# Counts behind the numerators, a new order of the first loads, and products of constants in TensorE's waits

## The chip, the cores and the metric

One NeuronCore of a Trainium2 chip runs the whole block. Its engines are TensorE (PE, with its weight loads as PEld), VectorE (DVE), ScalarE (ACT), GpSimd (POOL) and SyncE (SP, which here only issues DMA). Each runs its own program in order, and they meet at semaphores. DMA is issued by SP and ACT into a queue each, and by GpSimd into a third. The metric is the device time of one execution, in microseconds; the median of the runs is compared.

## The reference

A transformer block on 2048 tokens (16 sequences of 128) of width 256:

```python
# linear attention with a gate, 16 heads of 16
q, gate = LN(x) @ Wq.T, sigmoid(LN(x) @ Wg.T + bg)
k, v    = split(ctx @ Wkv.T)
f(t)    = where(t > 0, t + 1, exp(t))
attn    = (f(q) @ (f(k).T @ v)) / (f(q) @ f(k).sum() + 1e-6)     # per head
x2      = x + tanh(g_xattn) * ((attn * gate) @ Wo.T)
# mixture of 16 experts of width 176, 2 of them per token, and one shared expert
s   = sigmoid(LN(x2) @ gate_w.T)        # 4 groups of 4; the best 2 groups stay
top = the 2 best experts of these, weights normed to a sum of 1
out = x2 + tanh(g_ffn) * (shared(LN(x2)) + sum over top of weight * expert(LN(x2)))
# shared, expert: silu(t @ w1) @ w2
```

## The kernel before

The 16 tiles of 128 tokens are worked in 8 pairs, numbered 0 to 7. A pair passes through: a norm of x (statistics on VectorE, the scale on GpSimd in `norm_scale`, L504, the product on ACT in `norm`, L626); a turn of the normed rows on TensorE (`transpose_first`, L1193, into the bank `ps_t`); the projection of the context to keys and values (`project`, L1202, or `project_split`, L1213); the projections to queries and gate; key and query features; the summary of a pair (`summarize`) with its mask (`mask_summary`, L845, on VectorE); numerators and denominators (`attend`, TensorE); the division (`divide`, L857, VectorE); a second turn, the gate, the output projection, the residual (`residual`, L882); a second norm, a third turn and the router's logits. The engines work on neighbouring pairs at the same time: while a pair is projected, the pair before it is divided and the one before that is normed a second time.

Pairs 0 and 1 use plain float32 products. From pair 2 on each operand is split into a high and a low part; ACT writes the high part (L661), GpSimd the low part (`low_part`, L529), and three products stand for one: `project_split` has twelve, six for each of the pair's two tiles.

Nothing plans the order: it is written out by hand for each engine, and a wait on one engine holds all that its program has behind it. The first loads are issued by SP and ACT, each into its own queue, at the top of their programs (L393 to L397, L617 to L624). SP's loop then loads the context and a part of the expert weights of pair i when the projection of pair i-1 is done (L413).

Routing goes by chunks of four tiles (two pairs). When a chunk's scores are there, VectorE finds the two experts of each token (`mask_groups`, `pick_expert`). TensorE counts with 0/1 products how many tokens before each one chose the same expert (`count_slots`, L1323), into a bank that is `ps_t` for chunks 0, 1 and 3. VectorE reads the counts (`read_places`, L957) and makes of them the row's place (`slots`, L962). GpSimd sends the rows to their experts' places with indirect DMAs (`send`, L561): once with the first expert's payload, and once more when these have landed and VectorE has written the second expert's payload (`second_payload`, L969). `step_of_pair` (L976) is VectorE's order in one pair; `middle`, `early` and `late` are places in it where routing of a chunk is put. GpSimd's order at the end of the pairs is

```python
            send(1, 0)
            send(0, 1, 0, 2)
            second_rstd(PAIRS - 2)
            send(0, 1, 2)
            second_rstd(PAIRS - 1)
            send(1, 1)
            send(0, 2)
```

where `second_rstd` is the scale of the second norm, that ACT waits for. Behind the pairs TensorE computes the shared expert, mixed with the last pair's work, and then runs the experts over tiles of 128 sent rows, 47 in all, each loaded by SP. SP starts these loads when all rows of chunks 0 to 2 have landed.

Of the kernel before, what the change touches and what calls it, by code (L numbers as in the profile page):

```python
# [26 lines left out]
P = 128  # L27
# [31 lines left out]
def moe_block_kernel(nc, x, ctxT, g_xattn, g_ffn, wqT, wgT, bg, wkvT, woT, gate_wT, w1, w2, sw1, sw2,  # L59
# [33 lines left out]
    with ExitStack() as ctx:  # L93
# [67 lines left out]
        dest = sb("dest", [P, TOPK * B])  # L161
        xnT = sb("xnT", [P, KC, TOK])
# [119 lines left out]
        s_cst = sem("consts_loaded")  # L282
        s_x0 = sem("x_first_loaded")
# [3 lines left out]
        s_wkv = sem("wkv_loaded")  # L287
# [7 lines left out]
        s_setup = sem("small_constants_ready")  # L295
        s_tanh = sem("tanh_gates_ready")
# [95 lines left out]
        def _(sp):  # L392
            sp.dma_start(ctx_sb[:, :, :], ctxT_v[:, :, 0:TOK]).then_inc(s_ctx, 16)  # L393
            sp.dma_start(wkv_sb[:, :, :], wkvT.rearrange("(k p) n -> p k n", p=P)).then_inc(s_wkv, 16)
            sp.dma_start(x_all[:, 2:6, :], x_v[:, 2:6, :]).then_inc(s_x, 16)
            sp.dma_start(wg_sb[:, :, :], wgT.rearrange("(k p) n -> p k n", p=P)).then_inc(s_wg, 16)
# [101 lines left out]
        def _(pool):  # L498
            nc.gpsimd.memset(minus_one[:, :], -1.0).then_inc(s_all_sent, 1)
            nc.gpsimd.memset(eps[:, :], LN_EPS)  # L500
            nc.gpsimd.memset(minus_half[:, :], -0.5).then_inc(s_half, 1)
            pool.wait_ge(s_half, 1)
# [29 lines left out]
            def split_weight(n):  # L532
                whole, hi, lo, loaded = ((wkv_sb, wkv_hi, wkv_lo, s_wkv), (wq_sb, wq_hi, wq_lo, s_wq),
                                         (wg_sb, wg_hi, wg_lo, s_wg))[n]
                pool.wait_ge(loaded, 16)
                high_part(whole[:, :, :], hi)
                pool.wait_ge(s_hi, n + 1)
                low_part(whole[:, :, :], hi, lo, s_w_lo)
# [77 lines left out]
        def _(act):  # L616
            act.dma_start(x_all[:, 0:2, :], x_v[:, 0:2, :]).then_inc(s_x0, 16)  # L617
            act.dma_start(cst[:, :], consts).then_inc(s_cst, 16)
            act.dma_start(wq_sb[:, :, :], wqT.rearrange("(k p) n -> p k n", p=P)).then_inc(s_wq, 16)
            act.dma_start(bg_sb[:, :], bg).then_inc(s_small, 16)  # L620
            act.dma_start(gates[:, 0:1], g_xattn.partition_broadcast(P)).then_inc(s_small, 16)
            act.dma_start(gates[:, 1:2], g_ffn.partition_broadcast(P)).then_inc(s_small, 16)
            act.dma_start(wo_sb[:, :, :], woT.rearrange("(k p) n -> p k n", p=P)).then_inc(s_wo, 16)
            act.dma_start(gw_sb[:, :, :], gate_wT.rearrange("(k p) n -> p k n", p=P)).then_inc(s_gw, 16)  # L624
# [26 lines left out]
            act.wait_ge(s_setup, 2)  # L651

# [34 lines left out]
            def back(i, first):  # L687
# [7 lines left out]
                if not first:  # L695
                    act.wait_ge(s_a, i)
# [116 lines left out]
        def _(dve):  # L813
# [162 lines left out]
            def step_of_pair(i, middle=None, early=None, late=None):  # L976
# [603 lines left out]
```

## Time and profile before

| | |
|---|---|
| runs | 242.36, 242.53, 243.3 us; median 242.53 |
| profiled execution | 243.38 us, of which its span is 241.5 |
| TensorE | 219.6 us busy, 91% of the span, 1336 products |
| VectorE | 146.3 us, 61% |
| ScalarE | 109.2 us, 45% |
| GpSimd | 127.8 us, 53% |
| DMA | 35.44 MB, 147 GB/s in the mean |
| chain that ended last | TensorE 66%, VectorE 10%, DMA 8%, GpSimd 6% |

The span runs from the first to the last instruction of the profiled execution. TensorE's share says little here: its products are pipelined and their ends are modelled, and the three stages (pairs, routing and sends, experts) have different limits. The chain of waits, followed back from the last instruction, says what ended last in each stage.

### The profile page before, as it was taken

Reading aid. Unit: us, or ns where it says so; the run is one execution under the profiler, and the core shown is the slowest. Engines: PE = TensorE matmul, PEld = TensorE weight load, DVE = VectorE, ACT = ScalarE, POOL = GpSimd, SP = SyncE. Lnnn points to the kernel's source line nnn. Section 1 sums busy time; section 2 is a strip of 40 time slices with the busy share of each in tenths; the row PEclk is TensorE's granted clock in tenths of the full one; section 3 lists DMA queues with packets and bytes.
Section 4 is the critical chain, followed back from the end, with each engine's and each line's share of the span. In section 5 each row is a group of like instructions: output and inputs, shape, how many; then the busy total and the mean of one; then the engine's idle time right before and its main releaser. Section 6 shows DMA issues by size and latency. Waiting matters only on the chain.

```text
span 241.5 us, 4891 instructions
## 1 busy us (share of the span) xinstructions
PE 219.6 (91%) x1336; PEld 185.4 (77%) x1337; DVE 146.3 (61%) x436; ACT 109.2 (45%) x243; POOL 127.8 (53%) x169
## 2 busy tenths in 40 slices
PE   0788999999999799999999989999999999999950
PEld 0356799898989698965766779999899989989930
DVE  1425274646689976995886964444454566657760
ACT  0345458484848284806774443333333333333300
POOL 0964152526272476735677783655544566555560
PEclk9999999999999999999999999999999999999995
DMA  6794415050505057111023787856554676696331
GB/s 203 237 328 125 117 50 143 21 166 0 163 3 163 1 166 228 56 57 67 31 101 112 217 261 192 238 177 193 173 175 144 197 218 195 193 299 206 104 110 41
DMA packets 33567, 35.44 MB, mean 147 GB/s; under 512 B 4566, under 2 KB 31112, under 8 KB 33547
## 3 DMA queue, kind: packets, MB, share of 16 engines
q1 hardware_dynamic: 26912, 24.58, 35.3%
q0 software_dynamic: 3792, 8.43, 9.7%
q10 hardware_dynamic: 2843, 2.19, 2.9%
q8 instruction: 10, 0.16, 0.3%
q14 instruction: 10, 0.08, 0.1%
HBM read 22.41 MB, written 14.73 MB: 154 GB/s over the span
## 4 chain that ended last, share of the span: by engine, by line
PE 66%; DVE 10%; DMA 8%; POOL 6%; issue 4%; SPq 2%; POOLq 1%; ACT 0%; DVEq 0%; ACTq 0%
PE ps_nd L1454 11%; PE ps_o L1472 8%; PE ps_g L1472 8%; PE ps_o L1272 4%; PE ps_kv L1209 4%; POOL sent_rows L572 4%; PE ps_kv L1463 4%; DMA wkv_sb<-in_wkvT 3%; DMA sent_rows<-pay,slot_u 3%; PE ps_kv L1283 2%; PE ps_kv L1220 2%; PE ps_t L1444 2%; PE ps_q L1444 2%; PE ps_q L1232 2%; PE ps_g L1232 2%
## 5 line engine op out<-in xcount | busy, mean ns | idle before, releaser
L605 POOL DMA_INDIRECT expert_out<-y_sb,xg x47 | 49.1, 1044 | 37.1 <-DVE y_sb L1164 35.6
L1454 PE MATMUL ps_nd<-w_sb,xnT 128*128 (+1 forms) x188 | 35.8, 313 | 0.7 <-ACT xnT L792 0.7
L572 POOL DMA_INDIRECT sent_rows<-pay,slot_u x28 | 30.2, 1080 | 11.7 <-issue 6.4
L1156 DVE COPY xn<-ps_kv 88x256 f32<-88x256 f32 x47 | 19.7, 419 | 17.0 <-PE ps_kv L1463 17.0
L1454 PEld LDWEIGHTS ps_nd<-w_sb,xnT 128*128 128x128 f32 x188 | 28.2, 190 | 1.0 <-ACT early L739 0.9
L1472 PE MATMUL ps_o<-w_sb,xn 88*128 (+1 forms) x96 | 24.8, 381 | 0.0
L1472 PE MATMUL ps_g<-w_sb,xn 88*128 (+1 forms) x92 | 23.8, 380 | 0.0
L530 POOL TENSOR_TENSOR ctx_lo<-ctx_sb,ctx_hi 128x512 fp32r<-128x512 f32 x6 | 7.7, 1285 | 25.9 <-ACT ctx_hi L637 25.9
L799 ACT ACTIVATE h_sb<-ps_nd 128x176 f32<-128x176 f32 x47 | 14.9, 317 | 12.6 <-PE ps_nd L1454 12.6
L1164 DVE TENSOR_SCALAR y_sb<-ps_o,xg 128x256 f32<-128x256 f32 x24 | 11.6, 484 | 11.8 <-PE ps_o L1472 11.8
L792 ACT COPY xnT<-ps_q 128x256 f32<-128x256 f32 x24 | 8.9, 372 | 21.6 <-PE ps_q L1444 21.6
L792 ACT COPY xnT<-ps_t 128x256 f32<-128x256 f32 x23 | 8.6, 373 | 21.3 <-PE ps_t L1444 21.3
L1164 DVE TENSOR_SCALAR y_sb<-ps_g,xg 128x256 f32<-128x256 f32 x23 | 11.1, 484 | 11.5 <-PE ps_g L1472 11.5
L1463 PE MATMUL ps_kv<-cst,h_sb 128*88 128x128 f32 x94 | 17.9, 273 | 0.0
L1472 PEld LDWEIGHTS ps_o<-w_sb,xn 88*128 88x128 f32 x96 | 16.3, 190 | 1.7 <-issue 0.4
L1209 PE MATMUL ps_kv<-wkv_sb,ctx_sb 128*128 128x512 f32 x16 | 10.3, 803 | 7.7 <-DMA wkv_sb<-in_wkvT 7.7
L1472 PEld LDWEIGHTS ps_g<-w_sb,xn 88*128 88x128 f32 x92 | 15.6, 190 | 1.5 <-issue 0.3
L509 POOL TENSOR_TENSOR less_mean<-mv,minus_one 128x2 f32<-128x2 f32 x16 | 3.1, 197 | 24.4 <-DVE mv L824 23.4
L630 ACT ACTIVATE pay<-x_all,shift,rstd (+1 forms) x16 | 8.8, 594 | 15.5 <-POOL shift L514 15.5
L1272 PE MATMUL ps_o<-wo_sb,q_space 128*128 128x256 f32 x64 | 15.6, 387 | 0.0
L1395 PE MATMUL ps_nd<-w_sb,kv_space 88*128 88x256 f32 x64 | 14.8, 382 | 0.0
L835 DVE SCALAR_TENSOR_TENSOR kv_space<-kv_space 128x512 f32<-128x512 f32 x8 | 5.5, 692 | 15.2 <-ACT kv_space L670 15.1
(194 smaller groups left out, 513.7 us busy)
## 6 DMA issues: line engine op xcount, KB each, us to landing
xg<-sent_rows SPq DMA_DIRECT2D x47, 129.0 KB, 2.5
w_sb<-in_w SPq DMA_DIRECT2D x32, 176.0 KB
early<-expert_out SPq DMA_DIRECT2D x16, 256.0 KB, 3.6
ctx_sb<-in_ctxT SPq DMA_DIRECT2D x8, 256.0 KB, 2.7
out_x<-x_all SPq DMA_DIRECT2D x8, 256.0 KB, 3.3
sent_rows<-pad_row SPq DMA_DIRECT2D x12, 129.0 KB, 3.2
early<-in_x SPq DMA_DIRECT2D x1, 1280.0 KB, 15.0
expert_out<-y_sb,xg POOLq DMA_INDIRECT x47, 3.5
```

The lines of the kernel that those rows point to most:

```text
L572: pool.indirect_dma_start(sent_rows, bass.IndirectOffsetOnAxis(ap=slot_u[:, k, b:b + 1], axis=0), row, None).then_inc(s_sent[k][chunk], 16)
L605: pool.indirect_dma_start(expert_out, bass.IndirectOffsetOnAxis(ap=xg[:, t % RING, D:D + 1].bitcast(U32), axis=0), y_sb[:, t % YRING, :], ...
L792: nc.scalar.copy(xgT[:, u % 2, :], ps_xT[u % 2]).then_inc(s_xT, 1)
L799: nc.scalar.activation(h_sb[:, u % 2, :], ps_h[u % 2], ACT.Silu).then_inc(s_h, 1)
L1156: V.tensor_copy(hT[:, u % 2, :], ps_hT[u % 2]).then_inc(s_hT, 1)
L1164: V.tensor_scalar(y_sb[:, y_slot, :], ps_y[u % 2], xg[:, slot, D + 1:D + 2], None, ALU.mult).then_inc(s_y, 1)
L1209: last = mm(ps_kv[:, 512 * t:512 * t + 2 * D], ctx_sb[:, k, t * P:(t + 1) * P], wkv_sb[:, k, :], start=(k == 0), stop=(k == KC - 1))
L1272: last = mm(ps_o[:, t * D:(t + 1) * D], aT[:, k, t * P:(t + 1) * P], wo_sb[:, k, :], start=(k == 0), stop=(k == KC - 1))
L1395: last = mm(ps_down[h][:, t * D:(t + 1) * D], hsT[:, g % 2, n, rows], w2_sb[:, at:at + D], start=(n == 0), stop=(n == 1))
L1454: last = mm(ps_h[u % 2], xgT[:, u % 2, k * P:(k + 1) * P], w1_sb[:, bass.ds(e * (KC * HID) + k * HID, HID)], start=(k == 0), stop=(k == KC ...
L1463: last = nc.tensor.transpose(ps_hT[u % 2][:, h * P:(h + 1) * P], h_sb[:, u % 2, h * HH:(h + 1) * HH], ident)
L1472: last = mm(ps_y[u % 2], hT[:, u % 2, h * P:(h + 1) * P], w2_sb[:, bass.ds(e * (2 * D) + h * D, D)], start=(h == 0), stop=(h == 1))
```

## The change

Four things are done. The first loads are issued in another order: wkv in two halves, one on SP and one on ACT, then wq and wg on SP ahead of x; the identity apart from the other constants; the bias and the two gates by GpSimd; the output weights, the router's weights and the late x on SP, behind a wait for wg. `project` takes the contraction's halves in the outer loop, so that the first half can start alone. TensorE computes products of a tile of ones (`idle_products`), six ahead of pair 0's projection, two behind its turn and two behind its summary; nobody reads them. And in the pairs with counts, `attend` stands in front of `count_slots`; VectorE reads chunk 0's counts at the start of pair 6's step and chunk 1's behind pair 7's step, and chunk 1's slots stand behind pair 7's division; in pair 6 half of the projection stands in front of the turn.

```diff
@@ sync
             sp.dma_start(ctx_sb[:, :, :], ctxT_v[:, :, 0:TOK]).then_inc(s_ctx, 16)
-            sp.dma_start(wkv_sb[:, :, :], wkvT.rearrange("(k p) n -> p k n", p=P)).then_inc(s_wkv, 16)
+            sp.dma_start(wkv_sb[:, 0, :], wkvT[0:P, :]).then_inc(s_wkv[0], 16)
+            sp.dma_start(wq_sb[:, :, :], wqT.rearrange("(k p) n -> p k n", p=P)).then_inc(s_wq, 16)
+            sp.dma_start(wg_sb[:, :, :], wgT.rearrange("(k p) n -> p k n", p=P)).then_inc(s_wg, 16)
             sp.dma_start(x_all[:, 2:6, :], x_v[:, 2:6, :]).then_inc(s_x, 16)
-            sp.dma_start(wg_sb[:, :, :], wgT.rearrange("(k p) n -> p k n", p=P)).then_inc(s_wg, 16)
+
+            sp.wait_ge(s_wg, 16)
+            sp.dma_start(wo_sb[:, :, :], woT.rearrange("(k p) n -> p k n", p=P)).then_inc(s_wo, 16)
+            sp.dma_start(gw_sb[:, :, :], gate_wT.rearrange("(k p) n -> p k n", p=P)).then_inc(s_gw, 16)
             sp.dma_start(x_all[:, 6:B, :], x_v[:, 6:B, :]).then_inc(s_x_late, 16)
@@ gpsimd
             nc.gpsimd.memset(minus_half[:, :], -0.5).then_inc(s_half, 1)
+            pool.dma_start(bg_sb[:, :], bg).then_inc(s_small, 16)
+            pool.dma_start(gates[:, 0:1], g_xattn.partition_broadcast(P)).then_inc(s_small, 16)
+            pool.dma_start(gates[:, 1:2], g_ffn.partition_broadcast(P)).then_inc(s_small, 16)
@@ scalar
             act.dma_start(x_all[:, 0:2, :], x_v[:, 0:2, :]).then_inc(s_x0, 16)
-            act.dma_start(cst[:, :], consts).then_inc(s_cst, 16)
-            act.dma_start(wq_sb[:, :, :], wqT.rearrange("(k p) n -> p k n", p=P)).then_inc(s_wq, 16)
-            act.dma_start(bg_sb[:, :], bg).then_inc(s_small, 16)
-            act.dma_start(gates[:, 0:1], g_xattn.partition_broadcast(P)).then_inc(s_small, 16)
-            act.dma_start(gates[:, 1:2], g_ffn.partition_broadcast(P)).then_inc(s_small, 16)
-            act.dma_start(wo_sb[:, :, :], woT.rearrange("(k p) n -> p k n", p=P)).then_inc(s_wo, 16)
-            act.dma_start(gw_sb[:, :, :], gate_wT.rearrange("(k p) n -> p k n", p=P)).then_inc(s_gw, 16)
+            act.dma_start(wkv_sb[:, 1, :], wkvT[P:2 * P, :]).then_inc(s_wkv[1], 16)
+            act.dma_start(cst[:, 0:P], consts[:, 0:P]).then_inc(s_ident, 16)
+            act.dma_start(cst[:, P:], consts[:, P:]).then_inc(s_cst, 16)
@@
             nc.scalar.activation(tg[:, :], gates[:, :], ACT.Tanh).then_inc(s_tanh, 1)
-            act.wait_ge(s_setup, 2)
@@ back(i, first), ahead of the gate's tanh
-                if not first:
-                    act.wait_ge(s_a, i)
+                act.wait_ge(s_a, i) if not first else act.wait_ge(s_setup, 2)
@@ vector
-            def step_of_pair(i, middle=None, early=None, late=None):
+            def step_of_pair(i, middle=None, early=None, counted=None):
...
+                if counted is not None:
+                    read_places(counted)
...
-                if late is not None:
-                    late()
                 if not first:
                     residual(i - 1)
...
+            nc.vector.memset(idle[:, :], 1.0).then_inc(s_idle, 1)
             dve.wait_ge(s_x0, 16)
...
-            def place(c):
-                read_places(c)
-                slots(c)
...
-            step_of_pair(PAIRS - 3, lambda: mask_and_pick(0), lambda: pick_second(0), lambda: read_places(0))
-            step_of_pair(PAIRS - 2, lambda: slots(0), lambda: group_scores(1))
-            step_of_pair(PAIRS - 1, lambda: send_second_and_pick(0, 1), lambda: pick_second(1), lambda: place(1))
+            step_of_pair(PAIRS - 3, lambda: mask_and_pick(0), lambda: pick_second(0))
+            step_of_pair(PAIRS - 2, lambda: slots(0), lambda: group_scores(1), counted=0)
+            step_of_pair(PAIRS - 1, lambda: send_second_and_pick(0, 1), lambda: pick_second(1))
+            read_places(1)
...
             divide(k, lambda: aggregate(stats2, mv2, s_ln2))
+            slots(1)
             gated(k)
@@ tensor, project(i, first)
-                for t in range(2):
-                    for k in range(KC):
+                for k in range(KC):
+                    if first:
+                        pe.wait_ge(s_wkv[k], 16)
+                    for t in range(2):
@@
+            pe.wait_ge(s_idle, 1)
+            def idle_products(n):
+                for _ in range(n):
+                    mm(ps_o[:, 0:TOK], idle[:, 0:P], idle[:, :], start=True, stop=True)
+            idle_products(6)
             project(0, True)
-            pe.wait_ge(s_cst, 16)
+            pe.wait_ge(s_ident, 16)
             transpose_first(0)
-            pe.wait_ge(s_wq, 16)
-            pe.wait_ge(s_wg, 16)
+            idle_products(2)
             project_q_gate(0, True)
             pe.wait_ge(s_vones, 1)
             summarize(0)
+            idle_products(2)
             attend(0, True)
@@ the loop over pairs 2 to 7
                 if i == PAIRS - 2:
+                    project_split(i, (0,))
                     pe.wait_ge(s_places, 1)
-                transpose_first(i)
-                project_split(i)
+                    transpose_first(i)
+                    project_split(i, (1,))
+                else:
+                    transpose_first(i)
+                    project_split(i)
...
                 pe.wait_ge(s_sce, i - 1)
+                attend(i, False)
                 if i == PAIRS - 3 or i == PAIRS - 1:
                     count_slots((i - PAIRS + 3) // 2)
-                attend(i, False)
```

Left out are the new semaphores, the wait for either half of wkv in GpSimd's split of the weights, and the waits for wq and wg, which `project_q_gate` now has ahead of its first use of each.

## Rows read from the trace of the kernel before

**Rows 1.** Chain of waits, front: start us, us, what.
```profile
1.26 6.39 DMA wkv_sb<-in_wkvT
7.69 6.70 PE ps_kv L1209 x8
14.38 0.45 PE ps_t L1198 x4
...
22.44 0.44 PE ps_t L1198 x4
22.88 3.44 PE ps_kv L1209 x8
```

**Rows 2.** Waits of TensorE, 0 to 60: total us, times, longest.
```profile
PE ps_nd L1295 <- DVE sk_space L853: 1.0, 1, 1.0
PE ps_q L1264 <- ACT xnT L662: 0.8, 1, 0.8
```

**Rows 3.** Stretches: us, busy by engine, granted clock, DMA share, GB/s.
```profile
2.00:4.00 2.00, 0.00 (x0) 0.00 (x0) 0.00 (x0) 0.00 (x0) 0.00 (x0) 1.00 0.82 241
4.00:7.50 3.50, 0.00 (x0) 0.00 (x0) 1.29 (x7) 1.28 (x1) 1.21 (x4) 1.00 0.99 362
...
8.50:11.50 3.00, 3.00 (x5) 1.25 (x4) 1.75 (x6) 0.17 (x1) 2.92 (x2) 1.00 0.48 129
```

**Rows 4.** VectorE's wait for the gates: start us, us, instruction, idle before, releaser.
```profile
13.07 0.17 DVE L1036 TENSOR_SCALAR half_bg<-bg_sb 128x2 f32<-128x2 f32 x1 [2.76 <-DMA gates<-in_g_ffn]
```

**Rows 5.** Timeline of the front.
```profile
7.58 1.09 ACT L630 ACTIVATE xn<-early,shift,rstd 128x256 f32<-128x256 f32 x2 [0.67 <-POOL shift L514]
...
9.91 0.27 DVE L1032 MEMSET pad_row<- 128x258 f32 x1
```

**Rows 6.** Timeline, pairs 5 and 6.
```profile
79.39 0.22 PE L1326 MATMUL ps_t<-chosen,ones_b 128*128 128x48 bf16 x3
...
80.52 0.72 DVE L853 TENSOR_TENSOR sk_space<-ps_kv,head_mask 128x544 f32<-128x544 f32 x1
...
81.35 1.16 PE L1295 MATMUL ps_nd<-sk_space,q_space 128*128 128x136 f32 x8 [1.73 <-issue]
...
82.35 0.60 PE L1198 MATMUL ps_t<-cst,xn 128*128 128x128 f32 x4
...
83.47 0.59 ACT L662 COPY xnT<-ps_t 128x512 f32<-128x512 f32 x1
...
84.82 1.29 POOL L530 TENSOR_TENSOR xnT_lo<-xnT,xnT_hi 128x512 fp32r<-128x512 f32 x1
...
86.44 1.19 POOL L572 DMA_INDIRECT sent_rows<-pay,slot_u  x1 [0.33 <-DVE slot_u L967]
```

**Rows 7.** Chain of waits, pairs 6 and 7 and the sends.
```profile
90.46 6.22 DMA sent_rows<-pay,slot_u
...
105.59 1.17 PE ps_nd L1295 x8
...
116.22 0.80 PE ps_t L1315 x8
...
122.91 0.95 POOL sent_rows L572
```

**Rows 8.** Timeline, pair 7 and the routing behind it.
```profile
104.78 0.72 DVE L853 TENSOR_TENSOR sk_space<-ps_kv,head_mask 128x544 f32<-128x544 f32 x1
...
106.75 0.96 POOL L572 DMA_INDIRECT sent_rows<-pay,slot_u  x1 [3.57 <-DVE slot_u L967]
...
108.70 0.76 DVE L869 TENSOR_TENSOR gate_space<-ps_nd,gate_space 128x256 f32<-128x256 f32 x2
109.00 0.20 POOL L509 TENSOR_TENSOR less_mean<-mv,minus_one 128x2 f32<-128x2 f32 x1
...
110.46 1.09 ACT L630 ACTIVATE pay<-x_all,shift,rstd 128x256 f32<-128x256 f32 x2 [7.09 <-POOL shift L514]
...
114.54 0.58 ACT L679 COPY early<-ps_t 128x512 f32<-128x512 f32 x1
```

More of the change, by code:

```diff
@@ L161, in moe_block_kernel @@
         dest = sb("dest", [P, TOPK * B])
+        idle = sb("idle", [P, TOK])
         xnT = sb("xnT", [P, KC, TOK])
@@ L282, in moe_block_kernel @@
         s_cst = sem("consts_loaded")
+        s_ident = sem("identity_loaded")
         s_x0 = sem("x_first_loaded")
@@ L286, in moe_block_kernel @@
         s_ctx = sem("ctx_loaded")
-        s_wkv = sem("wkv_loaded")
+        s_wkv = [sem(f"wkv_loaded_{k}") for k in range(KC)]
         s_wq = sem("wq_loaded")
@@ L295, in moe_block_kernel @@
         s_setup = sem("small_constants_ready")
+        s_idle = sem("idle_operand_set")
         s_tanh = sem("tanh_gates_ready")
@@ L532, in split_weight @@
             def split_weight(n):
-                whole, hi, lo, loaded = ((wkv_sb, wkv_hi, wkv_lo, s_wkv), (wq_sb, wq_hi, wq_lo, s_wq),
-                                         (wg_sb, wg_hi, wg_lo, s_wg))[n]
-                pool.wait_ge(loaded, 16)
+                whole, hi, lo, parts = ((wkv_sb, wkv_hi, wkv_lo, s_wkv), (wq_sb, wq_hi, wq_lo, [s_wq]),
+                                        (wg_sb, wg_hi, wg_lo, [s_wg]))[n]
+                for loaded in parts:
+                    pool.wait_ge(loaded, 16)
                 high_part(whole[:, :, :], hi)
@@ L1211, in project, with project_split @@
                 last.then_inc(s_kv_ps, 1)
-            def project_split(i):
+            def project_split(i, halves=(0, 1)):
                 pe.wait_ge(s_ctx_lo, i - 1)
                 pe.wait_ge(s_sk, i)
-                for t in range(2):
+                for t in halves:
                     products = [(c, w, k) for k in range(KC) for c, w in ((ctx_hi, wkv_hi), (ctx_hi, wkv_lo), (ctx_lo, wkv_hi))]
@@ L1221, in project_split @@
                                   start=(n == 0), stop=(n == len(products) - 1))
-                last.then_inc(s_kv_ps, 1)
+                if halves[-1] == 1:
+                    last.then_inc(s_kv_ps, 1)
             def feature_split(i, hi, lo, bank, done):
@@ L1259, in project_q_gate @@
                 for w, bank, done in ((wq_sb, ps_q, s_q_ps), (wg_sb, ps_g, s_g_ps)):
+                    if first:
+                        pe.wait_ge(s_wq if bank is ps_q else s_wg, 16)
                     if bank is ps_g and not first:
@@ L1307, in transpose_attention @@
                 last.then_inc(s_aT_ps, 1)
-            pe.wait_ge(s_wkv, 16)
             def logits(j):
```

## The prediction, made before the result was known

> **What bounds the kernel now.** I read the chain of waits first: the reader is to see which wait ends last in each stage. In the front it is one load and then TensorE: the chain waits for wkv until 7.65 us, runs the first projection L1209 for 6.70 us, turns pair 0's normed rows at 14.38 and pair 1's at 22.44 [rows 1]. The same eight projection records take 3.44 us in pair 1 [rows 1]. The clock row reads 1.00 from the start of the span [rows 3], so the level is read off durations: 6.70 / 3.44 = 1.95, which is 1.2 against 2.4 GHz. TensorE had done nothing before 7.69, then worked without a pause, and was at full speed after 6.7 us of work. The waits of TensorE name two more short stops in pair 0, 0.8 and 1.0 us [rows 2]. From pair 2 on TensorE leads, until routing starts beside pair 5. There the chain passes through VectorE, four row sends of GpSimd and a landing of 6.22 us, TensorE again in pair 7, and from 122.91 GpSimd's row sends back to back [rows 7]. So two places decide: when the first projection ends, and when the send of chunk 2 at 122.91 starts; all behind it hangs on it.
>
> **The front.** Call T the end of the first projection, 14.38 now. The whole front hangs on T, and pair 1 follows 8.06 us behind it [rows 1].
>
> Loads. Before, wkv (512 KB) came behind ctx on SP's queue, beside x and the 351 KB of constants on ACT's; it landed 6.4 us after its issue at 1.26 [rows 1]. What had to be in by 7.65 was 256 + 512 + 256 + 351 = 1375 KB. Now each queue has 256 KB and then half of wkv: 1024 KB. The queues move 362 GB/s in 4.0 to 7.5 [rows 3]; 351 KB less at that rate is 1.0 us, so wkv is in near 6.6; if the wait is in proportion to the bytes from first movement at 2.0, near 6.2. I take 6.3 (6.0 to 6.6).
>
> Products of constants. A memset of 128x256 costs VectorE about 0.27, by the one of 128x258 [rows 5]; done near 1.0, so TensorE starts near 1.1 (estimate: wkv's issue at 1.26 is already SP's second instruction [rows 1]). A 512-column record cost 6.70 / 8 = 0.84 at half clock; a product here is two records of 256 columns, 0.84 together; six are 5.0 us and end near 6.2, about when wkv lands. The price of TensorE's work here is nothing, as it waited until 7.69.
>
> T. At full clock the projection takes 3.44 and T is 6.3 + 3.44 = 9.75; at half clock 6.70 and T is 13.0 [rows 1]. Before, the clock rose behind 6.7 us of unbroken work; now about 5 us of products stand ahead of the projection and run into it. So I take most of it at full clock, near the row of pair 1: T = 10.2 (9.75 to 10.9, and 13.0 as the far end, which is rival D). The normed rows it then turns are ready at 8.67 [rows 5], x's place in its queue being the same.
>
> The two pairs of products behind it stand in the waits of 0.8 and 1.0 us [rows 2]; two products at full clock are four records at half of 3.44 / 8, or 0.86. The first overruns by about 0.06, the second fits: 0.1 in all. At half clock they would cost 0.9 and 0.7 more, but the clock is up by T in either case.
>
> Other moves, taken at nothing (0 to 0.5 lost). wq, wg, pairs 1 and 2 of x follow on SP; at 362 GB/s some 1.8 MB is in near 9, wq well before its use at T + 1.3. SP's wait for wg holds wo, gw, the late x and behind them SP's loop, hence pair 1's ctx: 1.8 MB more in the same queue, in near 15 to 16.5, against a need at T + 8.5 = 18.7. The constants without the identity come about 1 us later; behind its work on them VectorE waited 2.76 us, until 13.07 [rows 4], and part of that cover stays, since what it waits for next (x of pair 1) comes near 12. GpSimd issues three small loads ahead of its first work; by its nearest row, a send of 1.19 us [rows 6], that is 3.6 us or less, over near 4.6 and ahead of the norm whose end ACT needs at 7.58 [rows 5]. ACT loses five issues and is freer. ACT's wait for the bias moves behind its key features, which only loosens.
>
> Front: 14.38 - 10.2 - 0.1 = 4.1 us gained (3.4 to 4.6).
>
> **Pairs 5 and 6.** The counts of chunk 0 go behind pair 5's numerators. The numerators were not waiting for them: the counts' products end at 79.61, the numerators start at 81.35 right behind the mask of the summary, which ends at 81.24 [rows 6]. So they start no earlier: gain 0. The counts, about 0.3 us, now stand on TensorE's path, ahead of half of pair 6's projection (1.4 us, six of twelve products), and pair 6's rows are turned behind that, at 84.0 and not 82.35 [rows 6]. ACT copies them twice, so xnT, which ended at 84.06, ends near 85.8; GpSimd's low part, 1.29 us and at 84.82 because GpSimd was busy, starts at 85.9 and ends at 87.2 and not 86.11 [rows 6]. Two things wait for it. The q products reach the low part at 86.7 and wait to 87.2; it was 86.47: 0.75 late. The first send of chunk 0, queued behind it on GpSimd, goes from 86.44 to 87.4 [rows 6]. Its four rows landed after 6.22 us, beside the expert weights [rows 7]; these start only 0.4 later, so the landing moves by 0.3 to 0.6. VectorE waits for this landing ahead of pair 7's key features. I take 0.5 lost (0.2 to 1.0).
>
> **Pair 7 and the routing behind it** (times of before, without the shifts above). Here too the numerators, at 105.59, stand right behind the mask, which ends at 105.50 [rows 7, 8]: no gain. VectorE's slots of chunk 1 are moved from in front of the residual to behind the division. It is the same work in another order, and it ends where the division ended, at 109.46 [rows 8]. The division comes 0.75 earlier, but TensorE turns it only behind two shared products, which now stand 0.35 later behind the counts: no gain. GpSimd's next send waits for them. It started at 106.75 [rows 8]; 0.3 behind the slots, as at 86.44 [rows 6], it now starts at 109.75. Behind these two sends in GpSimd's order stands pair 6's second norm: 109.00 becomes 112.0 [rows 8]. ACT waited 7.09 us for that and normed at 110.46; now 113.5 [rows 8]. From there to ACT's copy of pair 6's turned rows it has 4.1 us of its own work (norm, a table load, two SiLUs, a copy), of which I leave 0.2 to pauses: the copy at 114.54 becomes 117.4 [rows 8]. TensorE's router product at 116.22 [rows 7] becomes 118.1: 1.9 lost. Pair 7's turn, shared products and the counts of chunk 2 follow it on TensorE, VectorE's slots of chunk 2 follow those, and the send at 122.91 follows these: 124.8. The other way there, two more sends from 113.6, landing near 117, VectorE's second payload 1.1 late, is shorter. Bounds: 1.0, if ACT gets its rows while the table loads lie elsewhere, and 3.0, GpSimd's whole delay. I take 1.9.
>
> **Sum.** The profiled execution took 243.38 us, 1.9 of it outside the span of 241.5, and the runs shown have a median of 242.53, 0.85 below it. 243.38 - 4.1 + 0.5 + 1.9 = 241.7; at the median, 240.8: 0.7% faster.
>
> **Rivals.** B, the late loss does not come: GpSimd's wait is absorbed, as ACT's 7.09 us and GpSimd's own wait of 3.57 [rows 8] look like room. Against it: these waits ended exactly at the things that now come later. Then -4.1 + 0.5: 238.9.
>
> C, the loads collide. The gates are one number sent to 128 partitions twice. While they were outstanding, until VectorE's wait for them ended at 13.07 [rows 4], the queues moved 129 GB/s at a share of 0.48 in 8.5 to 11.5, against 362 and 0.99 before [rows 3]. Now they are issued first, in a third queue, and may fall between 4 and 8. By 4.0 some 0.48 MB was in, 2 us of 241 GB/s [rows 3]; the remaining 0.54 MB at 129 GB/s takes 4.2 us; wkv at 8.2, T = 8.2 + 3.44 = 11.65, gain 2.6, and 242.3 in the end. Against it: the landing time alone does not prove that they were the cause. The Trainium skill (DMA: Bandwidth & Descriptors, section on queues, rings and completion order) says that a DMA engine takes its queues in turn, a packet of each; by that rule the small pieces get a turn with every large one and hold wkv up, which gives 242.3, and without it 240.8. The trace's 0.48 share agrees with it but does not prove it.
>
> D, slower: the clock does not hold. TensorE ends its six products, wkv is late, and the projection runs at half clock all the same. Place: TensorE between 6.2 and wkv's landing; price 3.26 us and the wait. With wkv at 6.3, T = 13.0 and the sum 243.6; with wkv at 7.65 as before, T = 14.35 and 245.0. It decides from T = 13.1 on, where the front's gain no longer covers the late loss by over 0.5%. For it: that products of constants raise the clock stands in no row; the one rise in the trace came behind projection products. Against: work is nearly unbroken from 1.1 on.
>
> **How the numbers follow.** Forecast 0.50, own range 239.8 to 241.9; B 0.18; C 0.17; D 0.15. About 1.2 us, 0.5%, is what a measurement here can tell from no change. Below 241.3: 0.35 of the forecast, B, 0.05 of C: 0.58. Above 243.7: 0.11 of D. Between: 0.31. The range leaves out D and the lowest part of B: 238.7 to 243.4.
>
> **What would show it.** Right: first projection records of 0.43 for the most part, T near 10.2, pair 1's turn near 18.4; GpSimd's wait for chunk 1's slots longer than 3.57, its second norm of pair 6 behind two sends, ACT's norm 3 us later than T's shift asks, TensorE waiting ahead of the router product of pair 6. Wrong: projection records of 0.84 to the end (D), wkv after 7.5 (C), or a send of chunk 2 as early as T (B).

## The result and the profile after

The changed kernel takes 248.13 us (median of 4 runs, 247.71 to 251.26), the kernel before 242.44 us in the same comparison: a ratio of 1.025, 95% interval 1.019 to 1.031. It is 5.7 us slower, where 1.7 us faster was forecast, and above all that the forecast and its rivals gave (245.0 at most). The profiled execution took 247.79 us with a span of 246.0, so it accounts for 4.4 us against that of before (243.38 and 241.5). Its mean granted clock is 0.980; the two executions that took longer, 248.48 and 251.26 us, had 0.974 and 0.967.

Where the time went, in the profiled executions (shift is the last product of GpSimd's `norm_scale`, which the norm of a pair waits for):

| event | before, us | after, us | difference |
|---|---|---|---|
| first projection ends (T) | 14.38 | 10.94 | -3.44 |
| rest of the constants usable for VectorE | 7.25 | 11.28 | +4.03 |
| shift of pair 1 ready on GpSimd | 15.64 | 19.97 | +4.33 |
| pair 1's rows turned, in the chain | 22.44 | 22.10 | -0.34 |
| numerators of pair 5 start | 81.35 | 81.51 | +0.16 |
| pair 6's rows turned | 82.35 | 85.50 | +3.15 |
| first send of chunk 0 | 86.44 | 88.91 | +2.47 |
| numerators of pair 7 start | 105.59 | 108.08 | +2.49 |
| first send of chunk 2 | 122.91 | 127.09 | +4.18 |
| end of span | 241.5 | 246.0 | +4.5 |

T came 0.7 us later than the 10.2 of the forecast, and almost none of its gain arrived: 0.3 us is left at pair 1, and nothing at pair 5. Then come two losses, 2.3 us from pair 5 to pair 7 and 1.7 us more by the send of chunk 2.

The chain of waits of after, in the front (start us, us, what; the row of before is [rows 1]):

```profile
2.31 8.95 DMA cst<-in_consts
11.28 0.23 DVE ones_b L1026
11.51 1.83 DVE tri_b L1027
...
13.50 2.30 DVE head_mask L1031
...
16.50 0.75 DVE stats L824 x2
...
17.59 0.74 POOL less_mean L520
...
20.07 0.74 DVE sk_space L858
...
20.94 1.16 PE ps_nd L1304 x8
22.10 0.44 PE ps_t L1202 x4
```

TensorE's projection isn't in it any more. The chain is one load, then VectorE's copies of it, then pair 1's statistics and norm, then the mask of pair 0's summary, which stands behind a wait for pair 1's shift in VectorE's program. The timeline of after shows why the copies are long (start us, us, engine, instruction, idle before and releaser):

```profile
7.22 3.72 PE L1215 MATMUL ps_kv<-wkv_sb,ctx_sb 128*128 128x512 f32 x8 [0.53 <-DMA wkv_sb<-in_wkvT]
...
11.28 0.23 DVE L1026 CAST ones_b<-cst 128x128 bf16<-128x128 f32 x1 [5.13 <-DMA cst<-in_consts]
11.32 1.93 POOL L538 TENSOR_TENSOR wkv_hi<-wkv_sb,cst 128x1024 fp32r<-128x1024 f32 x1 [3.63 <-DMA cst<-in_consts]
11.42 1.92 DVE L1027 CAST tri_b<-cst 128x128 bf16<-128x128 f32 x1
13.33 2.38 POOL L541 TENSOR_TENSOR wkv_lo<-wkv_sb,wkv_hi 128x1024 fp32r<-128x1024 f32 x1
13.41 2.38 DVE L1031 COPY head_mask<-cst 128x128 f32<-128x128 f32 x1
...
18.38 1.17 PE L1292 MATMUL ps_kv<-v_sb,kv_space 128*128 128x136 f32 x8 [2.60 <-issue]
```

The projection runs at full clock (3.72 us, against 6.70 in [rows 1]). The cast of tri_b has the size of the one of ones_b and takes 1.92 us instead of 0.23: it starts just behind GpSimd's wkv_hi and ends with it, and head_mask starts and ends with wkv_lo. A VectorE copy and a GpSimd split of this kind exclude each other here. The Trainium skill (SBUF — State Buffer, section "Who interferes with whom") has that rule: VectorE's copies and casts can take the port pair shared with GpSimd, for a whole instruction, and whoever comes second stands still. The rows agree to 0.1 us. The profile of before had one such copy already, beside wkv_hi; the other copies came ahead of the splits or between them:

```profile
7.78 1.89 POOL L527 TENSOR_TENSOR wkv_hi<-wkv_sb,cst 128x1024 fp32r<-128x1024 f32 x1 [0.23 <-DMA wkv_sb<-in_wkvT]
7.83 1.87 DVE L1026 COPY head_mask<-cst 128x8 f32<-128x8 f32 x1
```

With two copies held and not one, VectorE's work from the first cast up to half_bg takes 5.1 us (11.28 to 16.41), against 3.1 before (7.25 to 10.31).

Stretches of after in pairs 5 and 6 (us, busy by engine, granted clock, DMA share, GB/s):

```profile
80.00:82.00 2.00, 0.49 (x4) 0.52 (x5) 1.97 (x6) 0.00 (x0) 0.43 (x3) 1.00 0.00 0
82.00:86.00 4.00, 4.00 (x20) 3.24 (x20) 2.92 (x13) 0.00 (x0) 2.02 (x6) 0.57 0.01 2
86.00:90.00 4.00, 3.79 (x27) 3.27 (x26) 0.63 (x2) 3.51 (x7) 2.38 (x2) 1.00 0.26 76
```

The granted clock is 0.57 in 82 to 86, where before it was 1.00; in 82.4 to 85.8 alone it is 0.50, the lower of its two levels (1.2 GHz). The timeline there, beside [rows 6]:

```profile
81.51 1.29 PE L1304 MATMUL ps_nd<-sk_space,q_space 128*128 128x136 f32 x8 [1.98 <-DVE sk_space L858]
...
83.36 0.63 PE L1226 MATMUL ps_kv<-wkv_lo,ctx_hi 128*128 128x512 f32 x1
...
85.50 0.76 PE L1202 MATMUL ps_t<-cst,xn 128*128 128x128 f32 x4
...
86.34 0.39 PE L1226 MATMUL ps_kv<-wkv_lo,ctx_hi 128*128 128x512 f32 x1
```

TensorE was empty for 1.98 us ahead of the numerators, as the counts that used to stand there had gone behind them (1.73 us before [rows 6]); then the same product took 0.63 us, and 0.39 us again from 86 on. The forecast had these six products at 1.4 us; they took 2.8.

Pair 7 of after, beside [rows 7, 8]:

```profile
108.08 1.17 PE L1304 MATMUL ps_nd<-sk_space,q_space 128*128 128x136 f32 x8 [0.80 <-DVE sk_space L858]
...
112.06 0.96 POOL L584 DMA_INDIRECT sent_rows<-pay,slot_u  x1 [6.55 <-DVE slot_u L972]
...
114.31 0.20 POOL L520 TENSOR_TENSOR less_mean<-mv,minus_one 128x2 f32<-128x2 f32 x1
...
115.80 1.09 ACT L638 ACTIVATE pay<-x_all,shift,rstd 128x256 f32<-128x256 f32 x2 [10.10 <-POOL shift L525]
...
119.68 0.59 ACT L685 COPY early<-ps_t 128x512 f32<-128x512 f32 x1
...
120.32 1.07 PE L1323 MATMUL ps_t<-gw_sb,early 128*128 128x16 f32 x8 [0.94 <-ACT early L685]
...
127.09 0.96 POOL L584 DMA_INDIRECT sent_rows<-pay,slot_u  x1 [1.68 <-DVE slot_u L972]
```

GpSimd waits 6.55 us for the slots (3.57 before), the second norm of pair 6 queues behind the two sends, and ScalarE waits 10.10 us for it (7.09 before). The send of chunk 2 is 127.09 - 108.08 = 19.01 us behind the numerators; it was 122.91 - 105.59 = 17.32. So this part costs 1.7 us.

### The profile page after: what moved, and what is told of

Same layout as the page of the kernel before. It is cut to its first block, busy times and chain, and to the rows that moved or that the text cites. A ratio compares the mean times of both kernels' runs of the same rounds, so it can differ in the third digit from the quotient of the medians.

```text
span 246.0 us, 4935 instructions
## 1 busy us (share of the span) xinstructions
PE 226.2 (92%) x1356; PEld 190.3 (77%) x1357; DVE 147.8 (60%) x437; ACT 109.1 (44%) x243; POOL 131.1 (53%) x172
## 4 chain that ended last, share of the span: by engine, by line
PE 63%; DVE 9%; POOL 8%; issue 7%; DMA 6%; ACT 2%; ACTq 1%; POOLq 1%; DVEq 0%
PE ps_nd L1475 12%; PE ps_o L1493 8%; PE ps_g L1493 8%; PE ps_nd L1416 6%; PE ps_kv L1484 4%; POOL sent_rows L584 4%; DMA cst<-in_consts 4%; PE ps_o L1281 3%; DMA sent_rows<-pay,slot_u 2%; PE ps_kv L1226 2%; PE ps_q L1465 2%; PE ps_t L1465 2%; PE ps_t L1323 2%; PE ps_g L1239 2%; PE ps_q L1239 2%
## 5 line engine op out<-in xcount | busy, mean ns | idle before, releaser
L584 POOL DMA_INDIRECT sent_rows<-pay,slot_u x28 | 31.2, 1113 | 15.9 <-DVE slot_u L972 8.7
L1416 PEld LDWEIGHTS ps_nd<-w_sb,kv_space 88*128 88x128 f32 x64 | 11.9, 190 | 2.5 <-issue 0.8
L1281 PEld LDWEIGHTS ps_o<-wo_sb,q_space 128*128 128x128 f32 x64 | 11.6, 190 | 1.7 <-issue 0.5
```

The source lines that it names most:

```text
L584: pool.indirect_dma_start(sent_rows, bass.IndirectOffsetOnAxis(ap=slot_u[:, k, b:b + 1], axis=0), row, None).then_inc(s_sent[k][chunk], 16)
L1281: last = mm(ps_o[:, t * D:(t + 1) * D], aT[:, k, t * P:(t + 1) * P], wo_sb[:, k, :], start=(k == 0), stop=(k == KC - 1))
L1416: last = mm(ps_down[h][:, t * D:(t + 1) * D], hsT[:, g % 2, n, rows], w2_sb[:, at:at + D], start=(n == 0), stop=(n == 1))
```

## Experiments

The theory after the result: the front's gain is lost to the late constants, and the late part costs 4.2 us, of which about 1.5 is TensorE's clock. Each kernel was timed against the kernel before, whose median was 242.26 us for e1 to e4, 242.67 for e5 to e8 and 242.32 for e9 to e12. The diffs are abridged.

**e1_front, e2_late: the two halves of the change.** The first is the change with pairs 5 to 7 as before; the second is the kernel before with only the edits of pairs 5 to 7.

> Only the front of the change (loads by need, identity apart, constant products on TensorE, wq and wg awaited where they are used); the order of pairs 5 to 7 is that of the kernel before. Theory: the first projection ends near 10.8 us instead of 14.38, but the rest of the constants lands about 11.3 instead of 7.2, VectorE and GpSimd are as late as before with mask_summary(0), and the gain has shrunk to 0.3 us by pair 1 and to nothing by pair 2: 242.2 to 242.9 us, no change. Rival 1, the front keeps its 3.6 us and the late part alone costs all of the loss and more: about 239 us, and then the late part alone must cost 9. Rival 2, the front itself makes it slower (the constants collide with the weights): 243.5 or more.

> Only the late part of the change (counts behind the numerators in pairs 5 and 7, half 0 of pair 6's projection ahead of its transposes, read_places and slots moved on VectorE); the loads and the start are those of the kernel before. Theory: all of the change's loss is here, 4.2 us: 2.5 in pairs 5 and 6 (1.5 of it from the granted clock of 0.50 between 82.4 and 85.8 us) and 1.7 in pair 7, so 246.3 to 247.3 us, with the same fall of the clock. Rival 1, the fall of the clock belongs to the changed start: then pairs 5 and 6 lose about 1, pair 7 1.7, 245.2 us, and the granted clock stays at 1.00. Rival 2, front and late part add: front loses as well, and this gives 244 to 245.5.

Measured: the front 245.26 us, ratio 1.013 (1.009 to 1.018), so 3.0 us slower alone; the late part 248.33, ratio 1.022 (1.014 to 1.029), 6.1 us slower. Each is slower than its theory had it. The front's time is that of its rival 2, though not by that rival's cause (the constants colliding with the weights: the half of wkv on ScalarE's queue took 5.1 us from issue to landing, against 6.0 in the change); the late part lies above all of its expectations. The halves sum to more than the whole. In the front's profile the constants were late as expected (first cast at 11.15), but TensorE's wait ahead of summarize(0) was now 3.09 us, and the stretches show the clock behind it:

```profile
15.00:17.00 2.00, 0.15 (x1) 0.00 (x0) 1.96 (x10) 0.52 (x2) 0.58 (x1) 1.00 0.96 316
17.00:24.00 7.00, 5.76 (x22) 5.41 (x23) 3.22 (x11) 1.41 (x3) 6.15 (x11) 0.51 0.95 264
24.00:26.00 2.00, 2.00 (x8) 1.06 (x7) 1.30 (x4) 0.59 (x1) 1.80 (x2) 1.00 0.06 19
```

Pair 1's rows are turned at 23.71, 1.8 us later than in the profiled run of the whole change, where the same wait was 2.60 us and the clock stayed. So the late constants don't only eat the gain, they can also cost a fall of the clock. The late part alone shows 0.50 in 81.5 to 84.5, as in the whole change, and a second fall in 122 to 126 us (0.57): there the send of chunk 2 goes 20.68 us behind the numerators of pair 7, where it was 19.01 in the change.

**e4_late_filled: the late part with TensorE's wait filled.**

```diff
                 pe.wait_ge(s_sce, i - 1)
+                if i == PAIRS - 3:
+                    pe.wait_ge(s_at, i)
+                    idle_products(3)          # into ps_n, which attend overwrites
                 attend(i, False)
```

> The late part alone, with three constant products (128x256, f32, into the bank that attend(5) overwrites) in the wait of TensorE ahead of attend(5), where the kernel before had its counts. Theory: with the wait filled the granted clock stays at 1.00 through pair 6's projection, pair 6's transposes come near 84.0 instead of 85.5, and 1.3 to 1.7 us of the late part's loss are gone: 244.7 to 245.6 us. Rival 1, the clock falls all the same, because of something else than the empty wait: equal to the late part alone within 0.5 us. Rival 2, the clock stays but the chain of pair 6 is set elsewhere (GpSimd or VectorE), so that less than 0.5 us comes back.

Measured: 246.36 us, ratio 1.016 (1.011 to 1.020), 2.0 us less than the late part alone. The stretches of this kernel:

```profile
80.00:82.00 2.00, 1.48 (x8) 1.00 (x6) 1.97 (x7) 0.00 (x0) 0.00 (x0) 1.00 0.00 0
82.00:86.00 4.00, 4.00 (x27) 3.51 (x28) 3.39 (x13) 0.88 (x2) 2.46 (x8) 1.00 0.01 2
```

With the wait filled the clock stays at 1.00, and pair 6's rows are turned 2.57 us behind the numerators' start, not 4.18 us as in the late part alone: 1.6 us from the clock, as the theory had it. The total missed its range by 0.8, as the range started from a loss of 4.2 us and the late part alone had cost 6.1. Rivals 1 and 2 fall. The other profiles agree: with the counts in their old place TensorE waits 1.68 to 1.74 us there and the clock stays at 1.00 (before, and the seven kernels here whose pairs 5 to 7 are those of before); without them it waits 1.97 and 1.98 us and the clock falls (e2_late and the change); with the wait filled it stays.

**e5_front_filled: the front with TensorE's wait ahead of summarize(0) filled.**

```diff
             pe.wait_ge(s_vones, 1)
+            idle_products(5)
             summarize(0)
```

> The front alone, with five more constant products (10 records of about 0.24 us) in TensorE's wait ahead of summarize(0), which was 3.09 us long in the front alone. Theory: the 3 us that the front alone is slower than before come from the granted clock of 0.50 between 16.9 and 24 us; with the wait filled the clock stays at 1.00, pair 1's turn comes at about 21.9 us instead of 23.7, and the kernel is level with the one before, 241.8 to 242.8 us. Rival: the clock falls for another reason, or the loss has another place: 244.5 us or more.

Measured: 244.05 us, ratio 1.0046 (1.0017 to 1.0074): 1.4 us slower than before, instead of 3.0. The clock is 1.00 through 17 to 24 us. Neither number was met: about half of the front's loss was the clock. In the profile pair 1 comes 0.17 us later than before, pair 7's numerators 0.5 us later (106.07), the last result 1.2 us. The last 0.7 us of that arise at 149 us, where the two kernels are the same: TensorE waits there for a load of sent rows, which took 5.44 us. Why it took so long is not shown.

**e3_small_last: the small loads behind the constants.** The front, with bg and the gates issued last.

```diff
-            pool.dma_start(bg_sb[:, :], bg)            # and the two gates, first on GpSimd's queue
             act.dma_start(cst[:, P:], consts[:, P:]).then_inc(s_cst, 16)
+            act.dma_start(bg_sb[:, :], bg)             # and the two gates
...
-            act.wait_ge(s_small, 48); tanh of the gates
             front(0, True, False)
+            act.wait_ge(s_small, 48); tanh of the gates
```

> The front alone as in the run of the front, with one thing moved: the loads of bg and of the two gates are issued behind the constants on ScalarE's queue, not first on GpSimd's, and the tanh of the gates stands behind front(0) on ScalarE. Theory: what held the constants back is the two broadcasts of one gate element to 128 partitions (the stretch that moved 83 GB/s instead of 230 to 280); behind the constants they cost nothing, the constants land at 8 to 9 us, and about 2.5 us of the 3.6 reach the end: 239.5 to 240.5 us. Rival 1, the constants are late because of the two halves of wkv and the identity ahead of them, and land at 10 to 11 anyway: 242 to 242.9. Rival 2, they land early, but GpSimd's splitting of the weights is the next bound and eats the gain: constants at 8 to 9, yet 241.8 or more.

Measured: 240.85 us, ratio 0.9936 (0.9913 to 0.9960), 1.4 us faster than before and 0.35 above the theory's range. In its timeline:

```profile
8.59 0.23 DVE L1026 CAST ones_b<-cst 128x128 bf16<-128x128 f32 x1 [2.44 <-DMA cst<-in_consts]
8.73 1.92 DVE L1027 CAST tri_b<-cst 128x128 bf16<-128x128 f32 x1
...
19.25 0.60 PE L1204 MATMUL ps_t<-cst,xn 128*128 128x128 f32 x4
```

The constants come 2.69 us earlier than after the change (11.28), and pair 1's rows are turned 2.69 us earlier (21.94). So the landing of the constants sets the end of the front. The gain over before is 2.7 us up to the routing (numerators of pair 7 at 102.87) and 1.9 at the end of the span. Rivals 1 and 2 fall.

**e10_gates_spread: broadcast or small pieces.** The front, with the gates read from 128 addresses each.

```diff
-            pool.dma_start(gates[:, 0:1], g_xattn.partition_broadcast(P)).then_inc(s_small, 16)
+            pool.dma_start(gates[:, 0:1], bg[:, 0:1], ...).then_inc(s_small, 16)      # the other likewise
```

> The front alone (e1_front), with the two gates loaded from the two columns of bg, 128 different addresses each, instead of from one element broadcast to 128 partitions; the queue, the order, the destinations and the 256 small pieces are the same, but the gates' values are not the reference's. Theory: what holds the constants back is that all pieces of a broadcast read one address; spread out they cost little, the constants land at 8 to 9.5 us instead of 11.2, and the stretch of 83 GB/s is gone. Rival: it is the number of small pieces, or the queue and the place in it; then the constants land at 10.5 to 12 us as before.

This kernel leaves out the gates' values, so its output is not the reference's. Measured: 242.78 us, ratio 1.0015 (0.9981 to 1.0048), level with before. The first cast is at 10.19, between theory and rival. Stretch 7.0 to 8.5 in the front alone, with the gates spread, and with the small loads last:

```profile
7.00:8.50 1.50, 1.50 (x5) 0.65 (x4) 0.00 (x0) 0.93 (x2) 0.46 (x2) 1.00 0.39 116
```

```profile
7.00:8.50 1.50, 1.50 (x4) 0.58 (x3) 0.00 (x0) 0.81 (x2) 0.58 (x2) 1.00 0.82 290
```

```profile
7.00:8.50 1.50, 1.50 (x5) 0.72 (x4) 0.00 (x0) 0.79 (x2) 0.60 (x2) 1.00 1.12 330
```

So the slow stretch is the broadcast of one address: spread, it moves 290 GB/s instead of 116 (92 to 116 in the four profiles with the broadcasts first), and the constants gain 1.0 of the 2.6 us. The other 1.6 go with the small pieces themselves, or with their place ahead of the constants; which of the two wasn't told apart. The total says little here, as in this profile too the clock fell in pair 0, to 0.50 in 18 to 21 us, behind a wait of 1.95 us.

**e6_loads_only: e3_small_last without any constant products.**

```diff
-            idle_products(6)       # ahead of the projection; the two pairs of products behind it go too
```

> The front with bg and the gates behind the constants (e3_small_last), without any of the constant products: only the new loads are left. Theory: pair 1's turn is set by VectorE's copies of constants and by GpSimd's splitting, not by TensorE's projection, so that the products are worth little: the projection ends about 2.4 us later (12 us instead of 9.7) and the end comes at the same time, 240.5 to 241.3 us. Rival 1, the projection's end does count: 242 to 243 us. Rival 2, with more of its time empty TensorE's clock falls in pair 0: 243.5 or more.

Measured: 241.56 us, ratio 0.9945 (0.9912 to 0.9977): 0.3 above the theory's range, but against before no different from e3_small_last. T is 1.3 us later (pair 0's rows turned at 10.83, not 9.53) and the mask of pair 0's summary only 0.45 later, as much as its constants were (9.05, not 8.59). So the products bought 1.3 us of T that pair 1 didn't need. In this profiled run the clock fell in pair 0 (mean 0.72 in 18 to 24 us): rival 2 happens, but its price didn't show in the median.

**e7_norm_first: the late part filled, with GpSimd's norm ahead of the sends.**

```diff
-            send(0, 1, 0, 2)
             second_rstd(PAIRS - 2)
-            send(0, 1, 2)
+            send(0, 1)
```

> The late part with the filled wait (e4_late_filled), and on GpSimd the second norm of pair 6 ahead of all sends of chunk 1 instead of behind their first two. Theory: 1.7 us of the late part's loss come from slots(1) behind the division, which holds GpSimd's send and with it the norm queued behind (shift of pair 6 at 114.3 instead of 110.2); with the norm first its shift comes near 110 us, ScalarE's copy near 116 instead of 118.4, the send of chunk 2 1.5 to 1.8 us earlier, so that the kernel stands 1.4 to 2.4 us behind the kernel before instead of 4.1: 243.7 to 244.7. Rival 1, the sends of chunk 1, now whole behind the norm, make second_payload(1) and with it the rest late: no gain, 246 or more. Rival 2, all of the loss goes, so that pairs 5 and 6 cost nothing: 242.5 or less.

Measured: 244.20 us, ratio 1.0055 (1.0029 to 1.0081), 1.5 us behind the kernel before, as the theory had it. Its timeline:

```profile
108.53 0.19 POOL L511 TENSOR_TENSOR less_mean<-mv,minus_one 128x2 f32<-128x2 f32 x1 [4.54 <-DVE mv L825]
...
110.55 1.04 POOL L574 DMA_INDIRECT sent_rows<-pay,slot_u  x1 [0.62 <-DVE slot_u L968]
...
115.78 0.59 ACT L680 COPY early<-ps_t 128x512 f32<-128x512 f32 x1 [1.82 <-PE ps_t L1251]
```

The norm starts at 108.53 instead of 113.07, ScalarE's copy is at 115.78 instead of 118.44, and the send of chunk 2 goes 17.61 us behind the numerators of pair 7 (124.16 and 106.55), not 19.02 as in e4_late_filled and 17.32 before. So the queue order on GpSimd is what made the late slots cost, and rivals 1 and 2 fall.

**e12_pairs_5_6: of the late part only pairs 5 and 6, filled.** Counts, read_places and slots of chunk 1 stand where the kernel before has them.

> Of the late part only what the change does in pairs 5 and 6 (counts behind the numerators of pair 5, read_places at the start of VectorE's turn 6, half 0 of the projection ahead of the transposes), with the filled wait; pair 7 has its counts, read_places and slots where the kernel before has them. Theory: pairs 5 and 6 cost 0.7 to 1.0 us at a kept clock, so the kernel is 0.5 to 1.1 us slower than before: 243 to 243.7. Rival 1, all that the late part still cost with the norm put first (1.5 us) is from pairs 5 and 6: 244 to 244.6. Rival 2, they cost nothing: 242.7 or less.

Measured: 243.26 us, ratio 1.0034 (1.0016 to 1.0052): 0.9 us slower, as the theory had it.

**e11_after_filled: the whole change with both waits filled.** The two fills of e4_late_filled and e5_front_filled.

> The whole change, with ten records of constant products more in TensorE's wait ahead of summarize(0) and six in the one ahead of attend(5), nothing else. Theory: of the 5.7 us that the change costs, the falls of the clock are 1.6 (front) and 2.0 (late), so the median is about 3.6 us lower, 244.2 to 245.2 us, and the granted clock is 1.00 from 8 us to the last tiles in the profile; what is left is the late constants and the late slots. Rival 1, the clock costs 1.5 in all, as in the profiled run of the change: 246.3 to 246.9. Rival 2, with the clock kept the front's 3.6 us come through, and the kernel is level with the one before or faster: 242.7 or less.

Measured: 246.89 us, and 246.09 without the longest of its four executions, which the ratio of 1.0166 (1.0117 to 1.0215) leaves out: about 4 us behind before instead of 5.7. The theory missed, rival 1 is nearest. In the profiled run the clock is 1.00 throughout, and in it pair 6's rows are turned at 83.92 (85.50 after the change), pair 7's numerators start at 106.01 (108.08), the span ends at 244.3 (246.0). So with the clock kept the profiled executions differ by 2.8 us: 0.4 from pair 5 to pair 7, 1.7 up to the send of chunk 2, 0.7 behind it. The executions lie between 245.55 and 249.71 us, with mean clocks of 0.982 to 0.989, where those of before have 0.984 to 0.989: what the longer ones lose, and where, is not shown.

**e8_setup_later, e9_norm_between: towards a better kernel.** The first is e3_small_last with ones_b, tri_b, the group masks, tile_no, region and dest moved into pair 1; the second also puts GpSimd's norm of pair 1 between the two parts of wkv's split, and VectorE's statistics of pair 1 ahead of half_bg.

```diff
-            nc.vector.tensor_copy(ones_b[:, :], const("ones"))     # ... and the others
+            step_of_pair(1, early=rest_of_setup)
...
-            split_weight(0)
-            first_rstd(1)
+            split_weight(0, lambda: first_rstd(1))                 # e9 only
```

> The front with bg and the gates behind the constants (e3_small_last), and VectorE's copies that pair 0 doesn't need (ones_b, tri_b, the group masks, tile_no, region, dest) moved from ahead of pair 0 into pair 1, between gated(0) and query_features(1). Theory: tri_b (1.92 us) and head_mask (2.38 us) are long because they stand still until GpSimd's split of wkv beside them ends; with head_mask first, ahead of the split, the statistics of pair 1 come before 13 us, first_rstd(1) starts when the split ends (13.1 instead of 14.9), and pair 1's turn comes 1.5 to 1.9 us earlier: 238.9 to 239.6 us. Rival 1, another wait is next (ScalarE's copies, wo and gw): less than 0.5 us, 240.3 to 241. Rival 2, the moved copies stand still beside GpSimd's split in pair 1 as well and take the gain there: 240.3 or more, with the gain to be seen up to pair 1 only.

> e8_setup_later, with GpSimd's first_rstd(1) between the high and the low part of wkv instead of behind both, and VectorE's statistics of pair 1 ahead of half_bg instead of behind it. Theory: VectorE's half_bg stood still for 2.12 us until GpSimd's low part ended, and the norm of pair 1 waited for it and then for nothing else; x of pairs 1 and 2 lands at 10.9 us, so the statistics end at 11.9, shift(1) comes near 13.3 instead of 16.3, pair 1's turn near 16.7 instead of 18.3, and the end 1.2 to 1.8 us earlier than with e8_setup_later: 237.9 to 238.8 us. Rival 1, ScalarE or TensorE's q and gate projections are next: less than 0.5 us, 239.3 to 240. Rival 2, the splits of wq and wg, now later, hold pair 2 back: the gain is there at pair 1 and gone at pair 2.

Measured: 239.90 us, ratio 0.9887 (0.9853 to 0.9920), and 239.82, ratio 0.9875 (0.9841 to 0.9908). Both beat both kernels, by 2.8 and 2.5 us against before; from each other they can't be told. Both are slower than their theories had it, by 0.3 and 1.0 us. e8 gained 0.95 us at pair 1 over e3 (18.30, not 19.25), not 1.5: half_bg stood still beside the split in its turn. Its timeline, and below it that of e9:

```profile
10.55 2.35 POOL L538 TENSOR_TENSOR wkv_lo<-wkv_sb,wkv_hi 128x1024 fp32r<-128x1024 f32 x1
10.82 2.12 DVE L1034 TENSOR_SCALAR half_bg<-bg_sb 128x2 f32<-128x2 f32 x1
```

```profile
13.27 0.19 POOL L522 TENSOR_TENSOR shift<-less_mean,rstd 128x2 f32<-128x2 f32 x1
13.41 2.35 POOL L538 TENSOR_TENSOR wkv_lo<-wkv_sb,wkv_hi 128x1024 fp32r<-128x1024 f32 x1
14.09 2.22 DVE L848 SCALAR_TENSOR_TENSOR q_space<-q_space 128x512 f32<-128x512 f32 x1 [0.73 <-ACT q_space L698]
```

In e9 the shift of pair 1 came at 13.27 as expected, but the split, moved behind it, now covered VectorE's query features: 2.22 us instead of 0.69. Pair 1 was turned at 18.89, later than in e8. The stall wasn't removed, it went to the next VectorE instruction of two inputs in SBUF. The time is that of rival 1, the cause is in none of the rivals.

## Why the prediction was wrong

**T: nearly right.** Forecast 10.2 (9.75 to 10.9), measured 10.94: wkv came at 7.2 and not 6.3, and the eight records took 3.72, nearly all at full clock. Rival D, that the products wouldn't raise the clock, fell in its own place.

**"Pair 1 follows 8.06 us behind" T, and the other moves "taken at nothing": this step failed, and with it nearly all of the front's 4.1 us.** The 8.06 us were a distance in one trace, not a dependence. Pair 1's shift was ready at 15.64 before, 4.8 us ahead of the mask of pair 0's summary that needs it (20.40); that slack was the most that the front could give, less whatever the chain of the shift lost. It lost 4.3: the constants came 4.0 us later and not "about 1", VectorE's work on them took 2.1 longer, as two copies and not one met a split, and GpSimd's norm took 1.0 longer (two of its 128x2 instructions 0.74 and 0.64 us instead of 0.2, beside VectorE's two-input ones); against that the 2.8 us of wait of [rows 4] were used up. The prediction read that wait as cover of which "part stays"; but the cover went at once, as the work ahead of it moved by more than the wait. In the whole change 0.3 us of the gain is left at pair 1 and none at pair 5. e3_small_last shows it: the constants 2.69 us earlier, pair 1 2.69 us earlier. So does e6_loads_only, where T is 1.3 us later and the mask only 0.45. And even the loads of before don't hold pair 1 at 8.06: in the profile of e12_pairs_5_6, which has them, the first projection took 5.17 us and not 6.70, pair 0's turn starts 1.75 us earlier (12.47, not 14.22), pair 1's only 1.22 (21.06, not 22.28).

**Rival C had the collision and the wrong victim.** The gates did slow all queues, to 92 to 116 GB/s for about a microsecond and a half. But the second half of wkv took 5.1 us from issue to landing with the small loads first (e1_front) and 5.2 with them last (e3_small_last). It was the constants behind it that waited, and the price of the small loads was 2.7 us at pair 1 (e3_small_last), not 1.5.

**Pairs 5 and 6: the term of 0.5 was right at full clock, and left out the clock.** From the numerators of pair 5 to those of pair 7 it is 24.24 us before and 24.65 to 25.07 in the four profiles with the wait filled, so the term is 0.4 to 0.8 us; the timing of e12_pairs_5_6 gives 0.9. In the change it is 26.57, 2.3 more than before, so 1.5 to 1.9 us are the clock. The prediction noted that the counts leave the place ahead of the numerators and counted their 0.3 us where they went; it didn't ask what TensorE's empty time without them does to the level of its clock, though the same question decided its own rival D.

**Pair 7: right.** Forecast 1.9, measured 1.7, by the steps named: slots behind the division, GpSimd's norm behind the sends, ScalarE's wait, the router product. e7_norm_first takes all but 0.3 us of that loss away by the one queue edit. Rival B, that the late loss is absorbed, falls.

**Sum.** -4.1 + 0.5 + 1.9 became 0.2 + 2.3 + 1.7, and 0.3 more behind the send of chunk 2: 4.5 us of span. The medians differ by 5.7. The rest lies in which executions were profiled: that of before was 0.9 us above its median, that of after 0.3 below. Where the clock fell in the two longer executions after isn't known.

## What to carry to other kernels

A distance between two events in a trace isn't a dependence: before a gain on one engine is passed on, look for the slack of every other input of the next shared event, as that slack is all that can arrive. In that sum a wait counts as cover only up to its length. When work is taken out of the time in which TensorE waits, count what it did there for the clock too, and look for the same hole wherever the change makes another engine late. And put loads of single elements broadcast to all partitions behind the loads that something waits for.

## What the runs showed of the hardware

- Two broadcasts of one 4-byte element to 128 partitions held all queues to 92 to 116 GB/s over 1.5 us (four profiles); the same number of pieces from 128 addresses left them at 290 (e10_gates_spread).
- VectorE's casts and copies stood still for as long as a GpSimd split of weights ran beside them: 1.92 and 2.38 us for instructions that take about 0.2; a two-input VectorE instruction 2.22 instead of 0.69 (e9_norm_between).
- TensorE's granted clock fell to 0.50 behind waits of 1.98 us (pair 5) and 3.09 us (pair 0), for 3.4 and about 7 us; with constant products in the same waits it stayed at 1.00. It also stayed behind a wait of 2.60 us in pair 0 of the change. Executions of one kernel differ in it (0.980 to 0.967 in the mean, 247.71 to 251.26 us, after the change).
